# Down weights of all routed experts kept in on-chip memory for the last token group of a mixture of experts

**Profiler page.** How to read it: one execution, slowest core, us unless ns; L and a number is a source line. 1 busy time by engine, 2 the same in 40 slices (tenths; PEclk the granted TensorE clock), 3 DMA queues, 4 the chain that set the end, 5 groups by cost and what they waited for, 6 DMA issues and landing times.

```text
span 1601.1 us, 34625 instructions
## 1 busy us (share of the span) xinstructions
PE 1303.0 (81%) x11876; PEld 762.8 (48%) x11876; DVE 974.2 (61%) x2365; ACT 1082.0 (68%) x1781; POOL 528.5 (33%) x505
## 2 busy tenths in 40 slices
PE   6766777886789899988999899889997886888860
PEld 2211231352236554745475546544666575577650
DVE  7985466438843965498438864886467775223323
ACT  4999788967597799976987897768882431222220
POOL 1100111131553212326543445246424334503216
PEclk8987997988899999999999999999998997899985
DMA  7665403310122433453444554434346545579964
GB/s 210 217 197 119 86 1 95 77 53 27 67 86 61 132 95 78 116 124 107 139 109 123 146 148 111 133 97 149 95 126 189 147 119 147 165 192 232 257 171 119
DMA packets 228148, 202.55 MB, mean 127 GB/s; under 512 B 117099, under 2 KB 185875, under 8 KB 227987
## 3 DMA queue, kind: packets, MB, share of 16 engines
q1 hardware_dynamic: 203731, 155.24, 36.3%
q0 software_dynamic: 12288, 33.57, 6.5%
q10 hardware_dynamic: 11968, 11.54, 2.2%
HBM read 107.49 MB, written 67.63 MB: 109 GB/s over the span
## 4 chain that ended last, share of the span: by engine, by line
PE 45%; DVE 21%; ACT 21%; issue 7%; POOL 4%; DMA 1%; another core or an unknown queue 1%; POOLq 0%; SPq 0%; ACTq 0%; DVEq 0%
ACT tanh_tiles L1217 17%; PE psF L989 7%; PE psE L835 6%; PE psE L837 5%; PE psE L836 5%; PE psY L835 3%; PE psY L837 2%; PE psY L836 2%; PE psF L835 2%; POOL work L821 2%; DVE stats L1394 1%; PE psF L1156 1%; PE psF L837 1%; PE psF L841 1%; PE psF L836 1%
## 5 line engine op out<-in xcount | busy, mean ns | idle before, releaser
L1217 ACT ACTIVATE tanh_tiles<-feat,text_bias 128x512 f32<-128x512 f32 x1232 | 774.7, 714 | 76.6 <-DVE feat L1590 58.6
L989 PE MATMUL psF<-tanh_tiles,wslide 128*32 128x512 f32 x2464 | 374.5, 667 | 60.7 <-ACT tanh_tiles L1217 57.7
L1619 DVE TENSOR_TENSOR tile<-tile,psE 128x512 f32<-128x512 f32 x128 | 87.5, 684 | 159.8 <-ACT tile L1244 76.9
L768 POOL TENSOR_TENSOR hid<-tile,hid 128x512 f16<-128x512 f32 x76 | 88.4, 1163 | 251.2 <-ACT hid L1236 250.0
L821 POOL TENSOR_TENSOR work<-work 128x512 f16<-128x512 f32 (+1 forms) x80 | 95.5, 1197 | 228.0 <-DVE work L1756 228.0
L1236 ACT CAST hid<-tile 128x512 f16<-128x512 f32 x128 | 78.6, 614 | 133.5 <-DVE tile L1619 116.5
L792 POOL DMA_INDIRECT xs_rows<-xs,slot_i x128 | 127.2, 993 | 118.2 <-issue 32.0
L835 PE MATMUL psY<-down,hid 128*128 128x256 f16 x512 | 143.7, 281 | 18.4 <-issue 11.6
L836 PE MATMUL psE<-xg,up_hi 128*128 128x128 f16 x768 | 148.1, 222 | 9.5 <-issue 9.2
L837 PE MATMUL psE<-xg,up_lo 128*128 128x128 f16 x768 | 147.6, 221 | 9.7 <-issue 9.5
L835 PE MATMUL psE<-xg,up_hi 128*128 128x128 f16 x768 | 148.2, 221 | 6.9 <-issue 5.9
(11 more groups left out here) (302 smaller groups left out, 2880.9 us busy)
## 6 DMA issues: line engine op xcount, KB each, us to landing
down<-down_split SPq DMA_DIRECT2D x208, 256.0 KB
y_rows<-hid SPq DMA_DIRECT2D x52, 256.0 KB
xs_rows<-peakT SPq DMA_DIRECT2D x24, 512.0 KB, 6.8
y_rows<-tanh_tiles ACTq DMA_DIRECT2D x44, 256.0 KB
down_split<-hid SPq DMA_DIRECT2D x18, 256.0 KB, 3.4
xscan<-in_x SPq DMA_DIRECT2D x8, 512.0 KB, 5.2
x<-in_x SPq DMA_DIRECT2D x8, 512.0 KB, 5.4
w_lin<-w_split SPq DMA_DIRECT2D x15, 256.0 KB
```

The costliest lines, as they stand in the source:

```text
L768: pool.tensor_tensor(hid_lo[:, n], tile[:, v.n % 2], hid_hi[:, n], ALU.subtract).then_inc(glo_done, 1)
L989: last = pe.matmul(psF[32 * j:32 * j + 32, RHO, :], wslide[:, c, 31 - g:63 - g], tanh_tiles[:, st.at(SETS, 2 * g + c) % HRING, j], start=g ...
L1217: act.activation(tanh_tiles[:, n % HRING, j], feat[:, c], ACT.Tanh, bias=text_bias[:, c, col:col + 1]).then_inc(h_ready, 1)
L1619: dve.tensor_tensor(tile[:, n], tile[:, n], psE[:, (2 * v.n + 1) % 3], ALU.mult).then_inc(g_done, 1)
```

**Old kernel.**

- time, median of 3 runs: 1599.17 us (1596.46 to 1602.15)
- the profiled execution: its time, its span: 1602.94 us, 1601.1 us
- mean granted clock of TensorE: 0.921 of full speed
- TensorE busy: 1303.0 us, 81% of the span
- chain that ended last: TensorE, VectorE, ScalarE, issue: 45%, 21%, 21%, 7%
- loads of down weights: 208, of 256 KB each
- traffic of the queue that has these loads: 155.24 MB of 202.55 MB

**Task.**

```
x = x + jnp.tanh(g_xattn[0]) * _L0_xattn_ref(_layernorm(x), ...)   # tanh scan over 77 text tokens
x = x + jnp.tanh(g_ffn[0]) * _L0_ffn_ref(_layernorm(x), ...)       # one linear layer
x = x + jnp.tanh(g_xattn[1]) * _L1_xattn_ref(_layernorm(x), ...)   # 16 heads
x = x + jnp.tanh(g_ffn[1]) * _L1_ffn_ref(_layernorm(x), ...)       # mixture of experts

# _L1_ffn_ref
topk_idx, tw = _route(x, router_w, bias)
combine = (jax.nn.one_hot(topk_idx, E) * tw[..., None]).sum(1)
h = jnp.einsum('td,edf->etf', x, gate_w)
u = jnp.einsum('td,edf->etf', x, up_w)
y = jnp.einsum('etf,efd->etd', jax.nn.silu(h) * u, down_w)
routed = jnp.einsum('etd,te->td', y, combine)
sh = jax.nn.silu(x @ sh_gate_w) * (x @ sh_up_w) @ sh_down_w
return routed + sh
```

**Modification.** The buffers of the attention (`xT`, `qT`, `K`, `V`, `peak`) and `work` become parts of one tile, `reused`. Its first 32 KB per partition are seen a second way, as `resident`: the two float16 halves of the down weights of all 16 routed experts. In step 9, slots 14 to 29, when attention and routing are over, the queue of SyncE loads them, one expert of 256 KB per slot. Units of the last group have no entries in the ring; their down products wait once for all 16 loads and take the weights from `resident` at an address from the register with the expert's number, which is kept until then. The other groups are worked as before.

```diff
-        if v.routed:
+        if v.routed and v.g < LASTG:
             v.entries = (entries, entries + 1)
...
+        reused = sb("reused", [P, WORK + REUSED // 2])
+        work, reused16 = reused[:, 0:WORK], reused[:, WORK:WORK + REUSED // 2].bitcast(F16)
+        resident = reused[:, 0:E * KC * D].bitcast(F16).rearrange("p (e a k d) -> p e a k d", e=E, a=2, k=KC)
...
+                if s == STEPS + 1 and 14 <= i < 14 + 1 * E and (i - 14) % 1 == 0:
+                    e = (i - 14) // 1
+                    if e == 0:
+                        sp.wait_ge(ids_ready, GROUPS)
+                        sp.wait_ge(slots_ready, GROUPS)
+                    sp.dma_start(resident[:, e].rearrange("p a k d -> p (a k d)"), down_dram[e]).then_inc(resident_loaded, 16)
...
-                owners.pop(v.n, None)
+                if v.entries:
+                    owners.pop(v.n, None)
...
-                n = v.entries[b if v.routed else 0]
-                pe.wait_ge(down_loaded[n % 4], 16 * (n // 4 + 1))
-                if v.routed:
-                    cut = [slice((2 * b + f) * P, (2 * b + f + 1) * P) for f in range(2)]
+                if v.entries:
+                    n = v.entries[b if v.routed else 0]
+                    pe.wait_ge(down_loaded[n % 4], 16 * (n // 4 + 1))
+                else:
+                    pe.wait_ge(resident_loaded, 16 * E)
+                cut = [slice((2 * b + f) * P, (2 * b + f + 1) * P) for f in range(2)]
+                if not v.entries:
+                    e = owners[v.n][b]
+                    wd = [[resident[:, bass.ds(e, 1), a, f].rearrange("p o d -> p (o d)") for f in range(2)] for a in range(2)]
+                    last = product(psY[:, bank % 2, b * D:(b + 1) * D], [(hid_hi[:, v.n % 4, cut[f]], hid_lo[:, v.n % 4, cut[f]],
+                                                                         wd[0][f], wd[1][f]) for f in range(2)])
+                    if b:
+                        owners.pop(v.n)
+                elif v.routed:
```

More of the change, by code:

```diff
@@ L78 @@
 GROUPS = STEPS // 2
+LASTG = GROUPS - 1
 CHUNKS = 2 * NT
@@ L85 @@
 XS = 47
+WORK = 7 * TOK
+REUSED = 4 * KC * TOK + 2 * KC * PAIRS + PCH * KC * (2 * P + HC) + 2 * NT * 32
 SCATTER = 6
@@ L308, in build, with part_of @@
         xn = sb("xn", [P, NT, D])
-        xT_hi, xT_lo = sb("xT_hi", [P, KC, TOK], F16), sb("xT_lo", [P, KC, TOK], F16)
+        reused = sb("reused", [P, WORK + REUSED // 2])
+        work, reused16 = reused[:, 0:WORK], reused[:, WORK:WORK + REUSED // 2].bitcast(F16)
+        resident = reused[:, 0:E * KC * D].bitcast(F16).rearrange("p (e a k d) -> p e a k d", e=E, a=2, k=KC)
+        def part_of(first, *shape):
+            flat = reused16[:, first:first + int(np.prod(shape))]
+            names = "abc"[:len(shape)]
+            return flat.rearrange("p (" + " ".join(names) + ") -> p " + " ".join(names), **dict(zip(names, shape)))
+        xT_hi, xT_lo, qT_hi, qT_lo = (part_of(KC * TOK * n, KC, TOK) for n in range(4))
+        K_hi, K_lo = (part_of(4 * KC * TOK + KC * PAIRS * n, KC, PAIRS) for n in range(2))
+        V_hi = part_of(4 * KC * TOK + 2 * KC * PAIRS, PCH, KC, P + HC)
+        V_lo = part_of(4 * KC * TOK + 2 * KC * PAIRS + PCH * KC * (P + HC), PCH, KC, P)
+        peak = reused[:, WORK + (REUSED - 2 * NT * 32) // 2:WORK + REUSED // 2].rearrange("p (t n) -> p t n", t=NT)
         eT_hi, eT_lo = sb("eT_hi", [P, KC, TOK], F16), sb("eT_lo", [P, KC, TOK], F16)
@@ L312, in build @@
         veps, dif, nwt = sb("veps", [P, NT]), sb("dif", [P, NT]), sb("nwt", [P, NT])
[L313 to L317, removed]
         peakT = sb("peakT", [P, TOK], F16)
@@ L339, in build @@
         ids = sb("ids", [1, 2, WORDS], I32)
-        work = sb("work", [P, 7 * TOK])
         x_flat = x[:, :, :, :].rearrange("p h t d -> p (h t d)")
@@ L477, in build @@
         down_loaded = [sem(f"down_loaded{n}") for n in range(4)]
+        resident_loaded = sem("resident_loaded")
         xv = a["x"].rearrange("b (h t p) d -> (b h) p t d", h=HALVES, p=P)
```

**Effect.** New time over old: 1.0098, so slower.

| | before | after |
|---|---|---|
| median | 1599.03 us (5 runs) | 1614.57 us (5 runs) |
| lowest, highest | 1595.43, 1602.15 | 1611.25, 1617.69 |
| profiled execution, span | 1601.1 us | 1612.8 us |
| loads of down weights | 208 to the ring | 160 to the ring, 16 resident |
| traffic of the queue with these loads | 155.24 MB | 146.85 MB |

The ratio is 1.0098, with a 95% interval from 1.0081 to 1.0115. The change made the kernel slower by about 1%, 13 to 18 us, and moved 8.4 MB less.

The account below looks back on a forecast made before the run. The prediction took the rate at which TensorE's queue hands out instructions as the bound. From 1599 us it added 13 us for address operations and took off 7 us of gains, giving 1605 us, range 1592 to 1618.

Parts of the forecast that it names:

- TensorE's queue sets the pace: Where the change reaches, the rate at which TensorE's queue hands out instructions sets the time, 5.76 us a pair of blocks.
- The address operations cost about 13 us net: Last group's down products: register addresses add 15 to 18 us over 24 pairs, about 13 us after partial hiding.
- lowering offsets: On TensorE's queue, lowering the offsets of two experts adds 0.36 us a pair.
- a quarter wrongly hidden: Down matmuls run longer than their issue, which was let hide a quarter of the added 15 to 18 us.
- The gains, forecast as 7 us: Removing 48 down loads wins about 7 us, at the last down load and in the stretch at DMA share 0.97.
- the last down load: End of the chain: this load, waited for during 3.56 us, goes, and about 2 to 3.5 us is won.
- a faster pace under less DMA traffic: In two 50 us stretches, half of the slower pace at DMA share 0.97 comes back, 2 us each, 4 us.
- The 16 loads at step 9 are far ahead of their use: The 16 resident loads at step 9 come well before they are needed; no cost was put into the sum.

**Why the time rose, and where the prediction was right and wrong.**

The kernel went from 1599.0 to 1614.6 us (ratio 1.0098). The main cause is on TensorE's queue: a down weight at an address from a register needs an address operation before its matmul, and the change adds 192 of them, of 46 ns each, eight to a pair of 128-row blocks. With these operations alone put into the kernel before, its ring loads kept, the time rose by 0.82%, 13.1 us. With constant addresses and everything else of the change kept, the time stood only 0.25% above before, 0.73% (11.7 us) below the change. The second cause is the 16 loads of 256 KB that bring the down weights on chip ahead of the last group: with 14 of them left out the time fell by 0.39% (6.2 us) with register addresses and by 0.53% (8.5 us) with constant ones. Against these stands the relief from the 48 loads into the ring of four buffers, 0.28% (4.5 us) with constant addresses. One way through the measured kernels is: before, plus 13.1 for the operations, minus 3.7 for the ring loads gone (1.0082 to 1.0059), plus 6.2 for the resident loads, which is 15.6 us. It ends at the change by construction, as each term is the difference of two neighbours; each term is known to about 4 to 6 us, and the middle one is not clear of noise. What tests that the costs are separate is that the operations cost about the same in three pairs of kernels (11.7, 13.1 and 13.9 us), and the loads in two (6.2 and 8.5 us), within the intervals.

**TensorE's queue sets the pace: right.** The prediction held that not DMA but the rate at which the queue hands out instructions bounds the last group. It read a pair of blocks every 5.76 us, from 25 loads of a pair's word in 138.2 us, which is right with their 24 distances, not 25; by the last 26 loads it is 5.82 us. With constant addresses and the DMA share down from 0.97 to 0.69 between 1450 and 1500 us, the pace became no better than 5.66 to 5.70 us; with the operations it was 6.14 to 6.27 us in five kernels, with a DMA share of 0.91 in one of them and 0.61 to 0.63 in the others.

**The address operations cost about 13 us net: right in size by luck.** The prediction took two or three operations of 32 ns per product and 0.36 us a pair for lowering offsets, 0.6 to 0.75 us a pair in all, and hid a quarter behind the down matmuls; that leaves 11 to 13.5 us, of which it took 13. The trace has two fused operations of 46 ns per product, 0.37 us a pair, and no further lowering. The measured step is 0.45 us (5.82 to 6.27) to 0.51 us (5.66 to 6.17) a pair, more than the operations' own time, so on balance nothing was hidden. Operations counted too high and a quarter wrongly hidden made up for each other. The idle time ahead of a pair's second half went from 0.19 to 0.56 us to 0.73 to 1.02 us, while gaps elsewhere in the pair shrank. What the step has beyond the operations' durations isn't explained by any run.

**The gains, forecast as 7 us: somewhat too large in all.** 2 to 3.5 us were to come from the last down load, and 4 us from a faster pace under less DMA traffic. Constant addresses with 2 resident loads gave 4.5 us in all (2 to 7 us by the interval), register addresses with 2 loads 3.7 us against the kernel before with register addresses. In the profiled executions the parts are near the forecast: the stretch behind the last word load got shorter by 2.4 us (12.6 to 10.2 us) and the pace gave 3.9 us (145.4 to 141.5), but the stretch ahead of the last group got 0.9 us longer; such differences have about a microsecond of scatter. The prediction read the last load's 3.56 us as a wait; they are the time from issue to landing, and TensorE stood idle for 0.62 us for it and for 1.47 us for the load ahead of it.

**"The 16 loads at step 9 are far ahead of their use": the step that failed.** They are early enough for the products that use them, which never waited for them. But they took the DMA engines from loads that others were about to need: 4.2 MB in some 33 us, a DMA share of 1.15 between 1390 and 1400 us, and a ring load of the group before that took 6.66 us, with TensorE idle for 5.42 us of it. The stretch ahead of the last group grew from 57.5 us to between 62.1 and 65.8 us in all four kernels with 16 loads, and was 58.4 us in both with 2. Issued from ScalarE's queue instead of SyncE's, the loads still made a ring load take 9.16 us, so sharing the DMA engines is enough to slow it; but TensorE's idle time for ring loads fell to 2.41 us and the time by 2.6 us, which is within the intervals, so the order in the queue may have a part. The prediction put no term into its sum for this, and that is the larger part of the 9.6 us by which 1605 us fell short of the measured time: 6.2 us for the loads and 3.3 us for the gains counted too high by the kernels with register addresses; by those with constant addresses 8.5 and 2.5 us, less 1.3 us for operations counted too high.

**The sum against its range.** The direction was forecast, at a chance of 0.52, and 1614.6 us lies in the range of 1592 to 1618 us, near its upper end. The range was wide enough to take in a cost that the sum had left out.

**What to carry to other kernels.**

Before loads are traded for data kept on chip and addressed by a register, look at what the engine's queue does per instruction: where the distance of matmuls shows that the queue sets the pace, count every address operation in full: here each of 192 cost 61 to 72 ns (11.7 to 13.9 us in all), more than its own 46 ns. The 48 loads that they replaced had cost about 4 us together. Price a block of early loads by who else uses the DMA engines at that moment, not by when its own data are needed; another queue and other slots in the program brought back 2.6 us each here, which is not clear of noise. And a DMA share near 1 doesn't show that DMA is the limit: with the share down from 0.97 to 0.69 only 4.5 us of 1599 came back.

**What the runs showed of the hardware that was not expected.**

After the idle 5.42 us of the change TensorE worked at its lower clock for a while. The down matmuls with 256 columns start 0.11 us apart up to 1387.54 us, and 0.21 us apart from 1398.48 to 1402.07 us (the rows of the chain above show the latter); the granted clock is 1.00 between 1380 and 1390 us and 0.76 between 1390 and 1400 us. The distances stand one to two, as the two levels of 2.4 and 1.2 GHz do. So this stall cost more than its own length: 17 matmuls took 3.6 us instead of some 1.8. The kernel with constant addresses and 16 loads shows the same behind its 5.03 us: 0.21 us from 1402.37 us on. It doesn't always follow: with the loads from ScalarE's queue, where TensorE was idle for 1.43 and 0.98 us, the granted clock was 1.00 from 1380 to 1400 us, as it was from 1390 to 1410 us with constant addresses and 2 loads.

A ring load of 256 KB that TensorE waited for took 6.2 to 9.2 us in the four traces with 16 resident loads. The DMA share doesn't tell these apart by itself: it was 1.07 to 1.15 between 1390 and 1400 us there, but also 1.01 and 1.06 between 1380 and 1390 us in the two kernels with 2 resident loads, whose ring loads took 2.69 and 2.84 us. The traffic in the same windows was 277 to 290 GB/s in the first four and 196 to 220 GB/s in the other two. The last down load of the kernel before took 3.56 us.
